# Three transfers of the first query stack go from SyncE's queue to ScalarE's queue

## The chip, the cores and the metric

The kernel runs on all 8 cores of one Trainium2 chip. Each core computes two of the 16 sequences, and no core talks to another. A kernel's time is the device time of its slowest core in microseconds (us); cores 0 to 3 sit on one die, 4 to 7 on the other.

## What is computed

One transformer block with adaptive normalization over x of shape 16 x 512 x 256: causal attention with 16 heads of width 16, then a channel mix over neighbouring tokens. Both branches are gated by rows computed from a condition vector.

```python
mod = (_silu(L0_c) @ L0_wmod).reshape(L0_c.shape[0], 6, 1, -1)
sa, ca, ga, sb, cb, gb = (mod[:, 0], mod[:, 1], mod[:, 2], mod[:, 3], mod[:, 4], mod[:, 5])
ga = (2 * (ga >= 0) - 1) * jnp.maximum(jnp.abs(ga), 0.25)
gb = (2 * (gb >= 0) - 1) * jnp.maximum(jnp.abs(gb), 0.25)
h = _layernorm(x, axis=-1) * (1 + ca) + sa
# attention: qkv = h @ in_proj.T, 16 heads, causal softmax of q k^T / 4, times v, @ out_proj.T
x = x + ga * _L0_attn_ref(h, ...)
h = _layernorm(x, axis=-1) * (1 + cb) + sb
# channel mix: sigmoid(xr @ W_r.T) * (square(relu(xk @ W_k.T)) @ W_v.T), xr and xk mixed from h and its left neighbour
x = x + gb * _L0_ffn_ref(h, ...)
```

## The kernel before

A core has `B = 2` sequences `b` of 512 tokens. Each is worked on in two halves `j` of 256 tokens, so there are four stages `s = 2 * b + j`, the quarters of the core's tokens. Everything is fp32; the matrix products for the scores run on stacked operands.

The whole program is one hand-written list, `SCHEDULE`. Each engine has a table of functions by step name, and `run` walks the list in order and calls the function of each step that is in that engine's table. So a step's place in the list fixes its place on every engine that has a function for it, and within one engine the instructions are executed in that order. Between engines there are only semaphores. Results of TensorE lie in 8 banks (`ring`), which `bank_plan` hands out.

The steps that matter here, for quarter (b, j):

- `load n`: SyncE issues the transfer of an input. `load 6` is `mod2_sb`, 1024 KB of weights; the trace calls its destination `gated_w`, the buffer that it lies in.
- `proj b which j`: TensorE computes the 256 projected query (`which` 0) or key (`which` 1) rows. ScalarE copies the result, rounded to a shorter mantissa, into `pieces` (the high part, counted by `hi_ready`; `pieces` is a view of `post_area`), and VectorE writes the remainder beside it (the low part, counted by `taken["dve"]`).
- `stack b which j`: three transfers bring the parts into the stacked operand `Qs[b]` or `Ks[b]`, where every fourth partition belongs to one part: for q the high part twice and the low part once. Each moves 256 KB inside the core's memory. The first two wait for `hi_ready`, the third for the low part. All three count up `stack_loaded[s][which]`.
- `max s u`: TensorE computes unscaled causal scores of one head pair from `Qs` and `Ks` (L504) and adds the mask (L516), VectorE takes the row maxima (L859, L867). The first step of a stage, `max s 0`, waits until the stacks of all quarters of that sequence up to this one have landed.
- `xn_t b j`: TensorE transposes the normalized tokens (L468), ScalarE applies scale and shift and writes `hT` (L662). `values b j`: TensorE computes the values (L587), ScalarE stores them in `Va` (L673).
- `gate`, `mod 1`: TensorE reads `mod2_sb` (L457, L437).

The piece of the list in which the change lies:

```python
proj 0 1 0; proj 0 0 0; xn_t 0 1; stats1 1 0; norm1 1 0; values 0 0; load 2; proj 0 1 1;
proj 0 0 1; stats1 1 1; stack 0 1 0; stack 0 0 0; values 0 1; load 6; stack 0 0 1; fill 0 1 3; xn_t 1 0; max 0 0;
norm1 1 1; stack 0 1 1; max 0 1; fill 0 1 0; fill 0 1 2; max 0 2; proj 1 1 0; xn_t 1 1; max 0 3-4; gate; mod 1; max 0 5;
fill 1 1 1; stack 1 1 0; max 0 6-7; max 1 0; fill 1 1 3; proj 1 0 0; max_t 0; max 1 1-3; stack 1 0 0; proj 1 1 1;
```

Of the kernel before, what the change touches and what calls it, by code (L numbers as in the profile page):

```python
# [5 lines left out]
P = 128  # L6
# [9 lines left out]
JQ = T // 2  # L16
# [7 lines left out]
BANKS = 8  # L24
NORMS = STAGES + len(CHUNKS)
NORMS_ON_ACT = (2, 3)
QUARTER = P // 4
HP = P // 2
SCALE = 1.0 / D ** 0.5
# [117 lines left out]
def adaln_attention_channel_mix_kernel(nc, x, q_w, k_w, v_w, late_w, small, mod1_w, mod2_w, out):  # L147
    f32, f32r, bf16 = mybir.dt.float32, mybir.dt.float32r, mybir.dt.bfloat16
# [3 lines left out]
    PLAN = bank_plan(ORDER)  # L152
# [3 lines left out]
    proj_at = {step: n for n, step in enumerate(step for step in ORDER if step[0] == "proj")}  # L156
# [4 lines left out]
    with ctx:  # L161
# [90 lines left out]
        FILLS = 4  # L252
# [61 lines left out]
        def difference(e, eng, c):  # L314
# [9 lines left out]
            else:  # L324
# [2 lines left out]
            eng.tensor_tensor(dif[:, :, cols], h2[:, :, 1 + at:1 + at + n], h2[:, :, at:at + n], ALU.subtract)\  # L327
                .then_inc(diff_done[c], 1)

        @block.sync  # L330
        def _(sp):

# [23 lines left out]
                    sp.dma_start(late_sb[:, what - 10, :, :], late_w[:, what - 10, :, :]).then_inc(late_loaded, 16)  # L356

            def stack(b, which, j):

                s = 2 * b + j  # L360
                at = slice(j * JQ, (j + 1) * JQ)
                dst = (Qs, Ks)[which][b]
                sp.wait_ge((q_filled, k_filled)[which][b], FILLS)
                sp.wait_ge(hi_ready, proj_at[("proj", b, which, j)] + 1)
                for k in ((0, 1), (0, 2))[which]:
                    sp.dma_start(dst[k:P:4, :, at].bitcast(f32), pieces[:, s % 2, which, 0, :, :])\
                        .then_inc(stack_loaded[s][which], 16)
                by, n = PLAN[("proj", b, which, j)][2]
                sp.wait_ge(taken[by], n)
                k = (2, 1)[which]  # L370
                sp.dma_start(dst[k:P:4, :, at].bitcast(f32), pieces[:, s % 2, which, 1, :, :])\
                    .then_inc(stack_loaded[s][which], 16)

            def max_t(s):

# [266 lines left out]
        def _(act):  # L642
# [33 lines left out]
            def proj(b, which, j):  # L676
# [3 lines left out]
                if s >= 2:  # L680
                    act.wait_ge(stack_loaded[s - 2][which], STACK)
                fn(pieces[:, s % 2, which, 0, :, :].bitcast(f32r), bankt.rearrange("p (i q) -> p i q", i=SL),  # L682
                   ACT.Copy).then_inc(hi_ready, 1)

            def max_t(s):
                bankt, _ = full_bank("max_t", s)
                if s >= 2:
                    act.wait_ge(m_loaded[s - 2], 16 * 2)
                fn(mT[:, s % 2, 0, :], bankt[0:H, 0:JQ], ACT.Copy, scale=-1.0).then_inc(m1_ready, 1)
# [74 lines left out]
            def norm2(c):  # L764
# [3 lines left out]
                if c > 0:  # L768
                    act.wait_ge(filled, PLAN[("xn2_t", last_user(c))][1])
                normalize(xn2[:, part, :], xin[:, b, tiles, :], STAGES + c, xn2_ready[c])  # L770

            run({"silu": silu, "xn_t": xn_t, "gate": gate,
                 "values": values, "proj": proj, "fill": fill, "max_t": max_t, "score": score, "pv": pv,
                 "attn_t": attn_t, "xn2_t": xn2_t, "key": key, "rec": rec, "norm1": norm1, "norm2": norm2})

        @block.vector
# [323 lines left out]
```

## Time and profile before

| | |
|---|---|
| time, median of 3 runs | 139.05 us (138.73 to 140.05) |
| the profiled execution's own time | 139.46 us |
| its span on the slowest core (core 3) | 137.7 us |
| spans of the 8 cores | 133.3 to 137.7 us |
| busy: TensorE, VectorE, ScalarE, GpSimd | 93%, 71%, 58%, 32% |

The span is the time from the first to the last instruction of a core; the execution's time holds 1.76 us more than the longest of them. The profile below is of core 3 where no other core is named. In it PE is TensorE's matmuls, PEld its weight loads, DVE VectorE, ACT ScalarE, POOL GpSimd, SPq and ACTq the issue of transfers by SyncE and by ScalarE; L504 is line 504 of the kernel. Times in a timeline count from the start of that core's span. An idle time in square brackets names the engine that the profile takes for its end; where several things were waited for, it can be another one, a transfer above all, since transfers are not named there.

### The profile page before, as it was taken

What the parts mean: (1) busy time and instruction counts of PE and PEld (TensorE: products, weight loads), DVE (VectorE), ACT (ScalarE), POOL (GpSimd) and SP (SyncE); (2) the same over time, 40 slices, a digit from 0 to 9 for tenths busy, and PEclk for the clock granted to TensorE, in tenths of its full rate; (3) what the DMA queues carried; (4) which work ended last, traced back from release to release, by engine and by line L of the source; (5) the groups of instructions that cost most, each with busy time, mean ns of one, the idle gap of its engine ahead of it and who ended that gap; (6) DMA issues with size and microseconds to landing.
All of it is one profiled execution on the core that took longest, in us unless ns stands there. A gap on an engine that the chain in (4) does not pass through costs nothing.

```text
span 137.7 us, 3271 instructions; the slowest of 8 cores (133.3 to 137.7 us)
## 1 busy us (share of the span) xinstructions
PE 128.2 (93%) x1292; PEld 95.7 (70%) x1292; DVE 97.9 (71%) x189; ACT 80.1 (58%) x117; POOL 43.4 (32%) x74
## 2 busy tenths in 40 slices
PE   6889899977999989998999899999999999999991
PEld 2258688856677646765666667768778779888981
DVE  6645818895399999958889967726795463586863
ACT  6953465760229345189735944799899743515540
POOL 5493022663004511041320661399251300002000
PEclk9999999996899999999999999999999999999999
DMA  3997597940536400069106100000000000100014
GB/s 93 197 171 228 205 276 248 363 135 30 204 121 186 164 0 0 12 208 301 33 5 124 38 0 5 6 4 5 0 0 5 0 0 0 76 2 5 5 71 152
DMA packets 9870, 12.66 MB, mean 92 GB/s; under 512 B 888, under 2 KB 7552, under 8 KB 9728
## 3 DMA queue, kind: packets, MB, share of 16 engines
q1 hardware_dynamic: 9712, 12.46, 30.3%
q8 instruction: 10, 0.16, 0.5%
q14 instruction: 4, 0.03, 0.1%
q10 hardware_dynamic: 144, 0.00, 0.1%
HBM read 4.98 MB, written 1.05 MB: 44 GB/s over the span
## 4 chain that ended last, share of the span: by engine, by line
PE 70%; DVE 16%; DMA 8%; issue 2%; ACT 2%; POOL 1%; SPq 0%; DVEq 0%; ACTq 0%
PE ring L587 18%; PE ring L561 13%; PE ring L479 9%; DVE rmax L867 9%; PE ring L541 8%; PE ring L504 7%; PE ring L614 5%; DMA mod_sb<-mod_w 4%; DMA xin<-x 4%; DVE rmax L859 3%; PE ring L570 3%; PE ring L516 2%; PE ring L579 2%; PE ring L604 1%; ACT PT L696 1%
## 5 line engine op out<-in xcount | busy, mean ns | idle before, releaser
L696 ACT ACTIVATE PT<-ring 128x1024 f32<-128x1024 f32 x40 | 38.7, 1034 | 2.8 <-PE ring L541 2.6
L867 DVE TENSOR_REDUCE rmax<-ring 128x2 f32<-128x768 f32 (+1 forms) x32 | 32.6, 1085 | 4.1 <-PE ring L516 3.9
L1039 POOL TENSOR_SCALAR_AFFINE_SELECT PT<-PT 128x512 f32<-128x512 f32 (+1 forms) x24 | 19.0, 803 | 37.8 <-ACT PT L696 37.8
L504 PE MATMUL ring<-Ks,Qs 64*128 64x256 f32 (+3 forms) x128 | 20.8, 376 | 3.0 <-DVE rmax L859 1.6
L561 PE MATMUL ring<-PT,Va 128*32 128x256 f32 (+1 forms) x384 | 19.4, 346 | 0.1
L541 PE MATMUL ring<-Qs,Ks 64*128 64x256 f32 (+1 forms) x192 | 18.6, 304 | 0.5 <-ACT PT L696 0.2
L1046 POOL TENSOR_TENSOR rs<-nw,powers 128x2 f32<-128x2 f32 (+1 forms) x9 | 6.4, 711 | 34.4 <-DVE nw L796 34.4
L479 PE MATMUL ring<-hT,qk_sb 128*128 128x256 f32 x64 | 17.0, 418 | 0.2 <-ACT hT L662 0.2
L561 PEld LDWEIGHTS ring<-PT,Va 128*32 128x32 f32 x384 | 12.0, 109 | 6.4 <-ACT PT L696 1.0
L541 PEld LDWEIGHTS ring<-Qs,Ks 64*128 64x128 f32 x192 | 13.2, 186 | 4.0 <-issue 1.9
L504 PEld LDWEIGHTS ring<-Ks,Qs 64*128 64x128 f32 x128 | 11.0, 185 | 7.2 <-issue 4.3
L859 DVE TENSOR_REDUCE rmax<-ring 128x6 f32<-128x768 f32 x16 | 14.6, 949 | 1.5 <-PE ring L516 1.5
L479 PEld LDWEIGHTS ring<-hT,qk_sb 128*128 128x128 f32 x64 | 12.8, 206 | 2.9 <-ACT hT L662 0.7
L682 ACT ACTIVATE post_area<-ring 128x512 fp32r<-128x512 f32 x8 | 4.8, 595 | 14.3 <-PE ring L479 14.3
L516 PE MATMUL ring<-mask_k,mask_q 64*128 64x64 bf16 (+1 forms) x192 | 12.2, 204 | 0.0
L807 DVE TENSOR_SCALAR norm_area<-xin,mv,rs 128x256 f32<-128x256 f32 x12 | 6.3, 564 | 6.8 <-POOL rs L1046 6.8
L920 DVE SCALAR_TENSOR_TENSOR post_area<-post_area,small_sb,h 128x256 f32<-128x256 f32 (+1 forms) x20 | 7.7, 446 | 4.2 <-PE ring L587 2.1
L849 DVE TENSOR_TENSOR post_area<-ring,post_area 128x512 fp32r<-128x512 f32 x8 | 5.4, 687 | 6.9 <-ACT post_area L682 3.5
L705 ACT ACTIVATE oT<-ring 128x512 f32<-128x512 f32 x8 | 4.8, 600 | 8.4 <-PE ring L561 8.4
L516 PEld LDWEIGHTS ring<-mask_k,mask_q 64*128 64x128 bf16 x192 | 5.7, 95 | 4.4 <-issue 1.7
L427 PE MATMUL ring<-aT 128*128 128x512 bf16 x22 | 7.2, 478 | 1.3 <-DVE aT L966 1.3
L738 ACT ACTIVATE post_area<-ring 128x512 f32<-128x512 f32 (+1 forms) x5 | 2.6, 511 | 9.6 <-PE ring L614 9.6
(83 smaller groups left out, 185.1 us busy)
## 6 DMA issues: line engine op xcount, KB each, us to landing
Ks<-post_area SPq DMA_DIRECT2D x12, 256.0 KB, 3.0
Qs<-post_area SPq DMA_DIRECT2D x12, 256.0 KB, 2.7
xin<-x SPq DMA_DIRECT2D x4, 256.0 KB, 5.0
gated_w<-mod_w SPq DMA_DIRECT2D x1, 1024.0 KB, 7.6
late_sb<-late_w SPq DMA_DIRECT2D x4, 256.0 KB, 4.7
out<-post_area SPq DMA_DIRECT2D x3, 256.0 KB, 2.1
mod_sb<-mod_w SPq DMA_DIRECT2D x1, 512.0 KB, 5.9
gate_sb<-gate_rows SPq DMA_DIRECT2D x2, 256.0 KB, 4.5
```

The costliest lines, as they stand in the source:

```text
L427: mm(free_bank(("warm", k)), warm_b[:, 0:P], warm_b[:, :], start=True, stop=True)
L479: last = mm(bankt[:, i * JQ:(i + 1) * JQ], qk_sb[:, which, c, i * P:(i + 1) * P], hT[b][:, c, j * JQ:(j + 1) * JQ], start=(c == 0), stop=( ...
L504: mm(ring[:, banks[par], at:at + w], Qs[b][rows, n, q * P:(q + 1) * P], Ks[b][rows, n, 0:w], start=(at == 0), stop=False, skip_group_check ...
L516: last = mm(diagonal, mask_q[rows, half, :], masks, start=False, stop=True, skip_group_check=True)
L541: last = mm(ring[:, banks[par], at:at + n], Ks[b][rows, NP * o + hh, kb * P:(kb + 1) * P], Qs[b][rows, NP * o + hh, j * JQ + q0:j * JQ + q ...
L561: last = mm(OT[CT * hh:CT * (hh + 1), base + JQ - n:base + JQ], Va[b][:, kb, head_of(par, NP * o + hh), :], PT[:, pt_slot(s, o, v), par, a ...
L587: last = mm(bankt[:, t * E:(t + 1) * E], actT[:, c, t * P:(t + 1) * P], w[:, c, :], start=(c == 0), stop=(c == EC - 1))
L696: fn(PT[:, k % PT_PAIRS, :, :], pair(("score", s, o, v)), ACT.Exp, scale=SCALE).then_inc(taken["act"], 1)
L859: v.tensor_reduce(out=rmax[:, s, :, u:H:PAIRS].rearrange("p t a -> p a t"), in_=banks[:, :, 0:3 * P].rearrange("p a (t k) -> p a t k", t=3 ...
L867: v.tensor_reduce(out=rmax[:, s, qh, n:H:PAIRS], in_=banks[:, :, 0:(qh + 3) * P], axis=AX.X, op=ALU.max)\
L920: last = v.scalar_tensor_tensor(out=dst[:, e, cols], in0=dif[:, e, cols], scalar=mu_sb[:, which, e:e + 1], in1=h2[:, e, at:at + n], op0=AL ...
L1039: g_.affine_select(out=part, in_=part, compare_op=ALU.is_ge, fill=0.0, base=0, pattern=[[0, 2], [0, heads], [1, P]], channel_multiplier=-1 ...
```

## The change

A set `STACKS_ON_ACT` names the stacks that ScalarE issues, here the one of q in the first quarter (b = 0, which = 0, j = 0). The body of SyncE's `stack` becomes a function that both engines call; SyncE leaves that stack out, and ScalarE gets a `stack` function in its table. The list, the waits, the banks and the bytes are the same.

```diff
+STACKS_ON_ACT = ((0, 0, 0),)
...
+        def stack_pieces(e, b, which, j):
+
+            s = 2 * b + j
+            at = slice(j * JQ, (j + 1) * JQ)
+            dst = (Qs, Ks)[which][b]
+            e.wait_ge((q_filled, k_filled)[which][b], FILLS)
+            e.wait_ge(hi_ready, proj_at[("proj", b, which, j)] + 1)
+            for k in ((0, 1), (0, 2))[which]:
+                e.dma_start(dst[k:P:4, :, at].bitcast(f32), pieces[:, s % 2, which, 0, :, :])\
+                    .then_inc(stack_loaded[s][which], 16)
+            by, n = PLAN[("proj", b, which, j)][2]
+            e.wait_ge(taken[by], n)
+            k = (2, 1)[which]
+            e.dma_start(dst[k:P:4, :, at].bitcast(f32), pieces[:, s % 2, which, 1, :, :])\
+                .then_inc(stack_loaded[s][which], 16)
...
             def stack(b, which, j):
...
+                if (b, which, j) not in STACKS_ON_ACT:
+                    stack_pieces(sp, b, which, j)
...
+            def stack(b, which, j):
+                if (b, which, j) in STACKS_ON_ACT:
+                    stack_pieces(act, b, which, j)
...
-                 "values": values, "proj": proj, "fill": fill, "max_t": max_t, "score": score, "pv": pv,
+                 "values": values, "proj": proj, "stack": stack, "fill": fill, "max_t": max_t, "score": score, "pv": pv,
```

SyncE's queue before, from the key stack of the first quarter on (`Ks0` and `Qs0` are the stacks of sequence 0):

```order
L366 DMA Ks0<-post_area 32x8x256 x2
L371 DMA Ks0<-post_area 32x8x256
L366 DMA Qs0<-post_area 32x8x256 x2
L371 DMA Qs0<-post_area 32x8x256
L350 DMA gated_w<-mod2_w 128x2048
L366 DMA Qs0<-post_area 32x8x256 x2
L371 DMA Qs0<-post_area 32x8x256
L366 DMA Ks0<-post_area 32x8x256 x2
L371 DMA Ks0<-post_area 32x8x256
```

The same stretch of SyncE's queue now (L339 and L344 stand for L366 and L371, L367 for L350):

```order
L339 DMA Ks0<-post_area 32x8x256 x2
L344 DMA Ks0<-post_area 32x8x256
L367 DMA gated_w<-mod2_w 128x2048
L339 DMA Qs0<-post_area 32x8x256 x2
L344 DMA Qs0<-post_area 32x8x256
L339 DMA Ks0<-post_area 32x8x256 x2
L344 DMA Ks0<-post_area 32x8x256
L392 DMA gate_rows<-gr 4x128 x2
```

The first group for `Qs0`, that of the first quarter, is gone, and the 1024 KB load follows the key stack directly; the second group for `Qs0` is the second quarter's.

ScalarE before, from the values of the first quarter (`values 0 0`) on; the two `post_area` rows are the high parts of k and q of the second quarter:

```order
L673 ACTIVATE Va0<-ring 128x32x16
L682 ACTIVATE post_area<-ring 128x512 x2
L673 ACTIVATE Va0<-ring 128x32x16
L662 ACTIVATE hT1<-ring,modc 128x256 x2
L755 ACTIVATE norm_area<-xin,nm,rs 128x256 x2
```

ScalarE now:

```order
L678 ACTIVATE Va0<-ring 128x32x16
L687 ACTIVATE post_area<-ring 128x512 x2
L339 DMA Qs0<-post_area 32x8x256 x2
L344 DMA Qs0<-post_area 32x8x256
L678 ACTIVATE Va0<-ring 128x32x16
L667 ACTIVATE hT1<-ring,modc 128x256 x2
```

The three transfers for `Qs0` stand behind the high parts of the second quarter (`proj 0 1 1` and `proj 0 0 1`) and ahead of `values 0 1` and of `hT1`, the transposed tokens of the third quarter.

## Rows read from the trace of the kernel before

**Rows 1.** Page, core 3: busy time, granted clock in slices, chain by engine.
```profile
PE 128.2 (93%) x1292; PEld 95.7 (70%) x1292; DVE 97.9 (71%) x189; ACT 80.1 (58%) x117; POOL 43.4 (32%) x74
...
PEclk9999999996899999999999999999999999999999
...
PE 70%; DVE 16%; DMA 8%; issue 2%; ACT 2%; POOL 1%; SPq 0%; DVEq 0%; ACTq 0%
```

**Rows 2.** All cores: span, mean granted TensorE clock (four of them).
```profile
core 1: 133.7 us, clock 0.997
core 2: 136.7 us, clock 0.985
core 3: 137.7 us, clock 0.988
...
core 6: 135.5 us, clock 1.000
```

**Rows 3.** Timeline, SyncE's queue, core 3: start, length (us), line, what, count.
```profile
17.41 0.61 SPq L371 DMA_DIRECT2D Qs<-post_area  x1
18.07 0.61 SPq L350 DMA_DIRECT2D gated_w<-mod_w  x1
21.18 1.25 SPq L366 DMA_DIRECT2D Qs<-post_area  x2
22.48 0.70 SPq L371 DMA_DIRECT2D Qs<-post_area  x1
...
25.49 0.95 SPq L371 DMA_DIRECT2D Ks<-post_area  x1
```

**Rows 4.** us to landing (last): issues at 17.41, 18.07, 21.18, 22.48, 25.49.
```profile
Qs<-post_area SPq DMA_DIRECT2D x1, 256.0 KB, 2.8
...
gated_w<-mod_w SPq DMA_DIRECT2D x1, 1024.0 KB, 7.6
...
Qs<-post_area SPq DMA_DIRECT2D x1, 256.0 KB, 4.9
...
Qs<-post_area SPq DMA_DIRECT2D x1, 256.0 KB, 6.8
...
Ks<-post_area SPq DMA_DIRECT2D x1, 256.0 KB, 5.9
```

**Rows 5.** Timeline, TensorE, core 3: start, length, form, idle before.
```profile
22.57 0.49 PE L504 MATMUL ring<-Ks,Qs 64*128 64x128 f32 x4
...
31.68 0.45 PE L504 MATMUL ring<-Ks,Qs 64*128 64x384 f32 x2 [1.48 <-DVE rmax L859]
...
32.12 3.68 PE L479 MATMUL ring<-hT,qk_sb 128*128 128x256 f32 x8
```

**Rows 6.** Timeline, ScalarE, core 3, 11 to 36 us.
```profile
20.51 0.60 ACT L682 ACTIVATE post_area<-ring 128x512 fp32r<-128x512 f32 x1 [0.25 <-PE ring L479]
...
22.73 1.02 ACT L662 ACTIVATE hT<-ring,modc 128x256 f32<-128x256 f32 x2
```

**Rows 7.** Timeline, TensorE, core 1, 20 to 38 us.
```profile
28.77 0.42 PE L504 MATMUL ring<-Ks,Qs 64*128 64x384 f32 x2
...
31.34 0.50 PE L504 MATMUL ring<-Ks,Qs 64*128 64x512 f32 x2
```

**Rows 8.** Timeline, TensorE, core 2, 20 to 38 us.
```profile
30.15 0.54 PE L504 MATMUL ring<-Ks,Qs 64*128 64x384 f32 x2 [1.20 <-DVE rmax L859]
...
34.37 0.50 PE L504 MATMUL ring<-Ks,Qs 64*128 64x512 f32 x2
```

**Rows 9.** By stretch, core 2; last three: clock, DMA share, GB/s.
```profile
28.00:29.00 1.00, 0.95 (x16) 0.70 (x16) 1.00 (x3) 0.91 (x1) 0.91 (x2) 1.00 0.07 24
```

**Rows 10.** Busy time by stretch, core 3, same columns.
```profile
26.00:28.00 2.00, 2.00 (x48) 1.65 (x50) 1.32 (x2) 1.51 (x4) 0.49 (x1) 1.00 1.09 366
...
32.00:34.00 2.00, 2.00 (x11) 1.59 (x10) 1.06 (x2) 0.00 (x0) 0.40 (x1) 0.55 0.05 10
```

**Rows 11.** Timeline, TensorE, core 6, 20 to 38 us.
```profile
30.90 0.44 PE L504 MATMUL ring<-Ks,Qs 64*128 64x384 f32 x2 [0.36 <-DVE rmax L859]
```

More of the change, by code:

```diff
@@ L358, in stack @@
             def stack(b, which, j):
[L360 to L372, printed above, removed]
+                if (b, which, j) not in STACKS_ON_ACT:
+                    stack_pieces(sp, b, which, j)
             def max_t(s):
```

## The prediction, made before the changed kernel had run

> **What bounds the kernel now.** The page comes first: TensorE is busy for 93% of the span and holds 70% of the chain that ended last, VectorE 16% [rows 1]. All engines work through one fixed order, so a wait of TensorE early in the program is kept unless VectorE or a transfer had slack to give back later. That this holds can be read by setting two cores side by side. Cores 1 and 2 run level up to the end of `max 0 7`. Then core 1 starts `max 1 0` at 28.77 us and core 2 only at 30.15, 1.38 us later, and by the next `max` step the distance is 34.37 - 31.34 = 3.03 us [rows 7, 8]. Their spans differ by 3.0 us [rows 2]. So what is lost near 30 us arrives at the end undiminished, one for one.
>
> That comparison also explains what core 3, the slowest, loses there. In core 2 one of the 16 transfer engines alone is still moving data between 28 and 29 us (a DMA share of 0.07 is one sixteenth) [rows 9]: the second quarter's key stack has a straggler, and `max 1 0` waits for it, not for the VectorE line named in brackets. In core 3 the last transfer of that stack is issued at 25.49 and lands 5.9 us later, at 31.39; TensorE starts at 31.68, 0.29 us behind it [rows 3 to 5]. TensorE's idle time there is 1.48 us in core 3, 1.20 in core 2 and 0.36 in core 6 [rows 5, 8, 11]; against core 1, which has none, core 2 lost 1.38, so I add 0.2 to each and count a loss of 1.68 in core 3 and 0.56 in core 6. In core 3 the granted clock is then 0.55 of full for 32 to 34 us, which is mostly 1.2 GHz instead of 2.4 [rows 10], and the next projection takes 3.68 us [rows 5]. From core 2 against core 1 the price of such a fall is 3.03 - 1.38 = 1.65 us. Core 6, which idled only 0.36 us, shows a mean clock of 1.000 [rows 2, 11].
>
> **What the change moves: SyncE.** Three issues of some 0.62 us leave SyncE's queue; the last began at 17.41 and the 1024 KB load behind it at 18.07 [rows 3]. That load starts some 1.9 us earlier. The q and k stacks of the second quarter behind it cannot be issued earlier, since they wait for ScalarE's high part, ready at 20.51 + 0.60 = 21.11; SyncE issues q's at 21.18 as before [rows 3, 6].
>
> **What it moves: ScalarE, the term that decides.** In ScalarE's order the three transfers stand behind the high part of `proj 0 0 1`. They need only the first quarter's parts, but ScalarE reaches them at 21.11, and no wait of their own matters by then. With the lengths that SyncE's twin group has, the third goes out 22.48 - 21.18 = 1.30 us after the first, at 22.41, where it went at 17.41 before [rows 3, 6]: 5.0 us later. Before, it landed at 17.41 + 2.8 = 20.2 us, and TensorE took up `max 0 0` at 22.57 [rows 3 to 5]: a slack of 2.4 us, which is overdrawn.
>
> When it lands now is not in the trace, and is bounded by rows. From below: 2.8 us, as with little traffic beside it, so 25.2 us. From above: 6.8 us, the slowest of the second quarter's q stack behind the big load [rows 4], so 29.2. In between there is a count of bytes: from 21.1 on, ScalarE's three transfers and SyncE's three of the second quarter are under way together, 6 x 256 KB = 1.57 MB; at 366 GB/s, what core 3 moved with all its transfer engines busy [rows 10], that is 4.3 us. An issue takes 0.6 us itself [rows 3], so the last data is through at 21.1 + 0.6 + 4.3 = 26.0 at the earliest, a latency of 3.6. The first q transfer of that crowd took 4.9 before, part of the big load still ahead of it [rows 4]. Between the two, nearer to the measured one, I take 4.5: landed at 26.9, TensorE at it 0.3 us later, at 27.2. **The new stall is 27.2 - 22.57 = 4.6 us**, from 2.9 (25.2 + 0.3) to 6.9 (29.2 + 0.3).
>
> TensorE then stands idle three times as long as where its clock fell before. I therefore charge the fall here too: 1.65 us. Its cover is thin: `max 0 0` to `max 0 2` are paced by VectorE and partly hide the half clock, but `proj 1 1 0` follows, and VectorE and ScalarE both need its result before the next maxima. Hence nothing is taken off.
>
> ScalarE itself loses about 1.9 us for three issues. Behind them stand `values 0 1` and the `hT` of `xn_t 1 0`, which began at 22.73 [rows 6] and would now begin near 23.5. Its first user, `proj 1 1 0`, comes after `max 0 2` and so after the stall: no cost. If the stall were not there, about 0.6 us of it would show.
>
> **What it gives back.** From the stall on the engines' demands come 6 us later, while the second quarter's key stack is issued where it was, by about 26 us, and its straggler (5.9 us) is in by some 32, against a need at about 36. So the wait at `max 1 0` goes, with 1.68 us in core 3 and 0.56 in core 6, and in core 3 the old fall of the clock goes with it, 1.65. The big load has its users in `gate`, after the stall, and gives nothing.
>
> **The sum.** Core 3: 4.6 + 1.65 - 1.68 - 1.65 = +2.9, so 137.7 becomes 140.6. Core 6 had only 0.56 to give back: 4.6 + 1.65 - 0.56 = +5.7, and 135.5 becomes 141.2. The slowest core is now core 6 or one like it, 141.2 against 137.7: +3.5. The execution's time had 1.76 us beside the span, so 139.46 becomes 143.0; against the median of the runs, 139.05, I forecast **142.6 us**. The kernel pays for all cores nearly alike what before only some paid.
>
> **The rule that speaks for the other side.** The page DMA: Bandwidth & Descriptors of the Trainium skill, section "Issuing engines are not separate DMA queues", says that transfers issued by several engines interleave on the same 16 DMA engines, and that issuing from more than one saves only the issuing sequencer's time. By that rule the change would be SyncE's 1.9 us and nothing more, the first rival below; the order on ScalarE is what it does not look at. That SyncE's and ScalarE's transfers share the engines is how I counted the bytes above; no row here shows it for two large groups at once, and were they apart, the latency would be the 2.8 of the lower bound.
>
> **The rivals.**
> - Faster: the three transfers land before 22.57 after all, and the big load's early start lets the slow transfer engine catch up, so that the key stack no longer delays `max 1 0`. This decides if ScalarE's issues go out by about 19.4 (22.57 less 2.8 and 0.3). Then every core looks like core 1 or 6: 135.5 - 0.56 = 134.9 against 137.7, so 136.3 us. For it: the parts were there when SyncE issued, by 17.41 [rows 3]. Against it: ScalarE's order, in which they stand behind work that ends at 21.11. Chance 0.05.
> - No change: the stall is at its short end, 2.9 us, and the clock doesn't fall for it or the fall is hidden behind the maxima. Core 6: 135.5 + 2.9 - 0.56 = 137.8, so 139.1 us. Against it: shorter idle times than this came with a fall. Chance 0.07.
> - Short stall with the fall: 137.8 + 1.65 = 139.5, so 140.8 us; 140.3 if ScalarE's issues don't wait for the last copy to finish but go out as it begins, 0.6 us earlier. Chance 0.12.
> - Long stall: the third transfer meets the slow engine as the second quarter's did, 6.8 us: stall 6.9, so 144.9 us; or the half clock holds twice as long after so long an idle time, another 1.65, so 144.3. Chance 0.14.
> - The forecast's own case, landing after 3.8 to 5.8 us: 141.9 to 143.9 us, the latency less or more than 4.5 by 0.7 and 1.3. Chance 0.62.
>
> **Range and chances.** No change of 1% or less (1.4 us) can be told by a measurement of this kernel. Below the range I leave the first two rivals, 0.12; it begins at 140.4, with the short stall, and ends at 145.1, just above the long one, with a little left over. Faster by over 1%: the first rival, 0.05. Within 1%: the second and a little of the third, 0.08. Slower by over 1%: 0.87.
>
> **What the profile of the changed kernel would show.** The issues of `Qs` on ScalarE's queue from about 21.1 us, after the second high part; 1024 KB issued by SyncE near 16.1; TensorE idle for some 4.6 us ahead of the first L504 in every core; a granted clock of half for the work behind it, also in cores 1 and 6; no idle time ahead of `max 1 0` and full clock in the projection that follows it; the spans of the cores closer together. I am wrong if the issues stand near 15 us, if they land within 3 us although the other group is under way, or if the distance between stall and end is not kept, because VectorE or ScalarE catch up behind it.

## The result and the profile after

The changed kernel takes 145.47 us (median of 4 runs) against 139.50 for the kernel before in the same session: a ratio of 1.049 (95% interval 1.045 to 1.054). The spans of the eight cores are 5.8 us longer in the mean. The forecast was 142.6 us with a range up to 145.1: the direction was right, the size was not, and the measured time lies outside the range. One of the four runs, at 157.13 us, was disturbed (the cores of one die had mean clocks of 0.81 to 0.85 and spans of 153 us and more); such runs are in the medians given below and in no ratio.

The page now shows core 5, the slowest. In the two slices of PEclk that read 5 and in a third one later the clock is at half speed, and DMA holds 11% of the chain:

```profile
PE 131.6 (92%) x1292; PEld 98.2 (68%) x1292; DVE 97.8 (68%) x189; ACT 80.2 (56%) x117; POOL 43.5 (30%) x74
...
PEclk9999999559999999999658999999999999999999
...
PE 64%; DVE 16%; DMA 11%; ACT 4%; issue 2%; POOL 0%; SPq 0%; ACTq 0%; DVEq 0%
```

These answer to [rows 1]. All cores, where [rows 2] had spans from 133.3 to 137.7 us:

```profile
core 3: 141.2 us, clock 0.974
core 4: 141.0 us, clock 0.988
core 5: 143.7 us, clock 0.953
core 6: 142.8 us, clock 0.975
```

The timeline of ScalarE in core 5 (start, length, line and tile, count):

```profile
18.02 1.15 ACT L687 ACTIVATE post_area<-ring 128x512 fp32r<-128x512 f32 x2
18.64 1.32 ACTq L339 DMA_DIRECT2D Qs<-post_area  x2
20.00 1.19 ACTq L344 DMA_DIRECT2D Qs<-post_area  x1
```

and that of SyncE's queue, same core:

```profile
14.10 0.60 SPq L367 DMA_DIRECT2D gated_w<-mod_w  x1
19.25 1.93 SPq L339 DMA_DIRECT2D Qs<-post_area  x2
```

The last number of a transfer's row is its time from issue to landing, here of ScalarE's third transfer and of the big load:

```profile
Qs<-post_area ACTq DMA_DIRECT2D x1, 256.0 KB, 5.4
...
gated_w<-mod_w SPq DMA_DIRECT2D x1, 1024.0 KB, 5.4
```

The third transfer goes out at 20.00 and lands at 25.4, where in core 3 before it went out at 17.41 and took 2.8 [rows 3, 4]. TensorE in core 5 shows what follows:

```profile
20.10 0.60 PE L473 MATMUL ring<-ident,norm_area 128*128 128x128 f32 x4
25.44 0.80 PE L509 MATMUL ring<-Ks,Qs 64*128 64x128 f32 x4 [4.74 <-DMA Qs<-post_area]
...
27.95 3.78 PE L484 MATMUL ring<-hT,qk_sb 128*128 128x256 f32 x8
...
35.79 0.42 PE L509 MATMUL ring<-Ks,Qs 64*128 64x384 f32 x2
...
68.84 0.45 PE L509 MATMUL ring<-Ks,Qs 64*128 64x384 f32 x2 [1.09 <-DMA Ks<-post_area]
```

A new idle time stands ahead of the first scores, the same in kind in all eight cores. Its bracket names a transfer: other than is said ahead of the prediction, a view can name one. The projection behind it takes 3.78 us as the one behind the old wait did [rows 5], and at 35.79, `max 1 0`, the old wait is gone. In core 6 the idle time is longest:

```profile
27.81 0.80 PE L509 MATMUL ring<-Ks,Qs 64*128 64x128 f32 x4 [5.61 <-DMA Qs<-post_area]
```

The clock of core 5 in stretches (third number from the right), where [rows 10] had 0.55 for one stretch only:

```profile
26.00:28.00 2.00, 2.00 (x23) 1.59 (x21) 1.48 (x3) 0.36 (x1) 0.00 (x0) 0.50 0.43 152
28.00:30.00 2.00, 2.00 (x7) 1.64 (x6) 1.27 (x2) 0.73 (x2) 0.00 (x0) 0.50 0.00 0
...
70.00:72.00 2.00, 2.00 (x19) 1.46 (x17) 1.62 (x3) 1.70 (x2) 0.83 (x1) 0.50 0.10 37
```

**The split used from here on.** A core's span is cut in four: *ready*, the time at which TensorE could begin `max 0 0` (the start of the transposes ahead of it and their 0.53 us); *stall*, from there to the start of `max 0 0`; *segment*, from there to the start of `max 1 1`, in which the old wait, the gate and the clock's falls lie; and *rest*, to the end. Mean over eight cores, lowest and highest in brackets:

| | ready | stall | segment | rest | mean span | slowest |
|---|---|---|---|---|---|---|
| before | 21.86 | 0 | 11.98 (9.99 to 13.38) | 102.06 (101.75 to 102.36) | 135.9 | 137.7 |
| changed | 21.52 | 5.04 (4.65 to 5.68) | 12.40 (11.58 to 13.00) | 102.77 (101.97 to 105.34) | 141.7 | 143.7 |

The mean core thus loses 5.04 + 0.42 + 0.71 - 0.34 = 5.8 us. A segment of 9.99 us is one with no wait and full clock: cores 1 and 7 had it before, no core has it now.

### The profile page after: what moved, and what is told of

Same layout as the page of the kernel before. It is cut to its first block, busy times and chain, and to the rows that moved or that the text cites. A ratio compares the mean times of both kernels' runs of the same rounds, so it can differ in the third digit from the quotient of the medians.

```text
span 143.7 us, 3271 instructions; the slowest of 8 cores (140.4 to 143.7 us)
## 1 busy us (share of the span) xinstructions
PE 131.6 (92%) x1292; PEld 98.2 (68%) x1292; DVE 97.8 (68%) x189; ACT 80.2 (56%) x117; POOL 43.5 (30%) x74
## 4 chain that ended last, share of the span: by engine, by line
PE 64%; DVE 16%; DMA 11%; ACT 4%; issue 2%; POOL 0%; SPq 0%; ACTq 0%; DVEq 0%
PE ring L592 13%; PE ring L566 13%; DVE rmax L876 9%; PE ring L546 8%; PE ring L484 8%; PE ring L509 7%; PE ring L619 5%; DMA Qs<-post_area 4%; DMA mod_sb<-mod_w 3%; DMA Ks<-post_area 2%; PE ring L575 2%; PE ring L521 2%; DVE post_area L858 2%; DVE rmax L868 2%; PE ring L584 2%
## 5 line engine op out<-in xcount | busy, mean ns | idle before, releaser
L509 PE MATMUL ring<-Ks,Qs 64*128 64x256 f32 (+3 forms) x128 | 22.4, 401 | 6.5 <-DMA Qs<-post_area 4.7
L566 PE MATMUL ring<-PT,Va 128*32 128x256 f32 (+1 forms) x384 | 20.7, 363 | 0.1
L546 PE MATMUL ring<-Qs,Ks 64*128 64x256 f32 (+1 forms) x192 | 19.5, 313 | 0.8 <-DMA Qs<-mT 0.4
L509 PEld LDWEIGHTS ring<-Ks,Qs 64*128 64x128 f32 x128 | 12.2, 204 | 10.4 <-DMA Qs<-post_area 5.0
L566 PEld LDWEIGHTS ring<-PT,Va 128*32 128x32 f32 x384 | 12.5, 114 | 7.4 <-issue 1.8
L546 PEld LDWEIGHTS ring<-Qs,Ks 64*128 64x128 f32 x192 | 13.9, 193 | 4.4 <-issue 1.9
L521 PE MATMUL ring<-mask_k,mask_q 64*128 64x64 bf16 (+1 forms) x192 | 13.0, 214 | 0.0
L521 PEld LDWEIGHTS ring<-mask_k,mask_q 64*128 64x128 bf16 x192 | 6.2, 101 | 4.9 <-issue 2.6
L720 ACT ACTIVATE Ks<-kpat 128x1024 fp32r<-128x1024 f32 x8 | 8.0, 1045 | 0.0
```

The lines of the kernel that those rows point to most:

```text
L509: mm(ring[:, banks[par], at:at + w], Qs[b][rows, n, q * P:(q + 1) * P], Ks[b][rows, n, 0:w], start=(at == 0), stop=False, skip_group_check ...
L521: last = mm(diagonal, mask_q[rows, half, :], masks, start=False, stop=True, skip_group_check=True)
L546: last = mm(ring[:, banks[par], at:at + n], Ks[b][rows, NP * o + hh, kb * P:(kb + 1) * P], Qs[b][rows, NP * o + hh, j * JQ + q0:j * JQ + q ...
L566: last = mm(OT[CT * hh:CT * (hh + 1), base + JQ - n:base + JQ], Va[b][:, kb, head_of(par, NP * o + hh), :], PT[:, pt_slot(s, o, v), par, a ...
L720: fn(Ks[b][:, 2 * part:2 * part + 2, :], kpat[:, :].unsqueeze(2).to_broadcast([P, 2, T]), ACT.Copy)\
```

## Experiments

"Before" in a line of results is the kernel before, run beside it on the same chip. The times of different sessions are not compared with each other.

### Where the lateness comes from

**The issues earlier in ScalarE's order**, behind the transposed tokens of the second quarter, where the third transfer's data is ready:

```diff
+                if (b, j) == (0, 1):          # ScalarE's xn_t
+                    stack_pieces(act, 0, 0, 0)
...
-                 "values": values, "proj": proj, "stack": stack, "fill": fill, ...
+                 "values": values, "proj": proj, "fill": fill, ...
```

> The changed kernel, with ScalarE's three issues moved up in its own order, from behind the high part of proj 0 0 1 to behind the hT of xn_t 0 1, where ScalarE sat idle; SyncE's queue is that of the changed kernel. Theory A (the place in ScalarE's order makes the loss): the third transfer goes out by about 17.7 us and lands by about 20.5 to 21, no stall ahead of max 0 0, no fall of the clock there; the load of 1024 KB still starts 2 us earlier than in the kernel before, so the wait at max 1 0 may shrink too: span of the slowest core 135 to 137.7, ratio to the kernel before 0.975 to 1.00. Theory B (a second queue beside SyncE's is itself what slows the transfers, or issues on ScalarE cost it time that counts): a stall of 2 us or more remains, ratio 1.02 or more.

Measured: 144.82 us against 139.18 before; 143.78 and 144.12 us in the two runs that may be compared, against 137.51 to 139.18. The stall did not go: 3.25 us in the mean (0.78 to 4.36). In core 3 the issues left at 15.30, 16.02 and 16.80, long before TensorE needed them, and TensorE still waited (one row of its timeline, then the landings of the load issued at 15.96 and of the third transfer):

```profile
26.83 0.80 PE L509 MATMUL ring<-Ks,Qs 64*128 64x128 f32 x4 [4.29 <-DMA Qs<-post_area]
```

```profile
gated_w<-mod_w SPq DMA_DIRECT2D x1, 1024.0 KB, 8.1
...
Qs<-post_area ACTq DMA_DIRECT2D x1, 256.0 KB, 10.0
```

A transfer of 256 KB took 10.0 us, longer than the 1024 KB beside it; in the other cores it took 7.5 to 10.0. So ScalarE's order alone is not the cause. The new theory: the big load on SyncE's queue, in rows of 8 KB, takes the transfer engines from the stack on ScalarE's queue, in rows of 1 KB.

**All issues on SyncE, the first q stack late:**

```diff
+                if (b, which, j) == (0, 0, 0):
+                    sp.wait_ge(hi_ready, proj_at[("proj", 0, 0, 1)] + 1)
...
-stack 0 1 0; stack 0 0 0; values 0 1; load 6; stack 0 0 1;
+stack 0 1 0; load 6; stack 0 0 0; values 0 1; stack 0 0 1;
```

> The kernel before, all issues on SyncE, but q's stack of the first quarter is held back to where ScalarE reached it: behind the 1024 KB load and until the high part of proj 0 0 1 is there; the second quarter's q stack follows behind it in the same queue. Theory A (lateness of the issue): nearly the same loss as the changed kernel, less what sharing the transfer engines cost: third issue 1.3 us after the first, landing after 2.8 to 3.5 us instead of 5.4 to 6.3, stall 2.5 to 3.5 us, ratio 1.02 to 1.04. Theory B (the second queue): no loss or under 1 us, ratio under 1.01.

Measured: 143.26 us, ratio 1.039 (1.027 to 1.050); stall 3.56 (2.95 to 4.83). Lateness and the load's early start on one queue, with ScalarE out of it, make most of the loss, so most of it needs no second queue. The third transfer took 2.6 to 5.2 us, the longest in core 2, with nothing issued shortly ahead of it but its own group and the load:

```profile
Qs<-post_area SPq DMA_DIRECT2D x1, 256.0 KB, 5.2
```

In the changed kernel the stall is 1.5 us longer; there the second quarter's q stack travels beside it and not behind it, which the next experiment takes by itself.

**The changed kernel, SyncE's second q stack held back until the first has landed:**

```diff
+                if (b, which, j) == (0, 0, 1):
+                    sp.wait_ge(stack_loaded[0][0], STACK)
```

> The changed kernel, but SyncE holds the second quarter's q stack back until the first quarter's, issued by ScalarE, has landed; so ScalarE's three transfers have the transfer engines for themselves. Theory A: latency of the third falls from 5.4 to 6.3 us to 2.8 to 3.2, stall 2.3 to 3.0 us instead of 4.7 to 5.7; with it the clock's fall may be the single one (1.6 us) instead of the long one (up to 3.0): ratio 1.015 to 1.03. If ScalarE's queue is slow by itself: latency stays above 4.5, ratio near 1.05.

Measured: 143.4 us, ratio 1.038 (1.028 to 1.049); stall 3.48 (2.37 to 4.25). Latency and stall came out longer than expected: the third transfer landed 2.6 to 5.0 us after its issue. And the latency does not say all: in core 0 it was 2.6 us, but the pair of issues ahead of it took 2.85 us instead of 1.32, so that the third left late. The load, issued at 14.31 and under way until 21.9, was still there. A row of ScalarE's timeline, and a stretch of core 0 (last three: clock, DMA share, GB/s):

```profile
18.88 2.85 ACTq L339 DMA_DIRECT2D Qs<-post_area  x2
...
21.00:22.00 1.00, 0.00 (x0) 0.00 (x0) 0.35 (x3) 0.00 (x0) 0.53 (x1) 1.00 0.07 24
```

The pair ended at 21.73, and from 21 us on a share of 0.07, one transfer engine of 16, was all that moved data. So the engines need not be full for an issue to stretch, and a latency counted from the issue alone hides part of the time. Why the issue waited is not shown.

### What the clock takes

**Work for TensorE in the stall:** 20 matmuls of 512 columns on zeros, ahead of the waits of `max 0 0`, their result unused.

```diff
+                for _ in range({(0, 0): 20}.get((s, u), 0)):
+                    mm(free_bank(("max", s, u)), warm_b[:, 0:P], warm_b[:, :], start=True, stop=True)
```

> The changed kernel, with 20 matmuls on zeros (128 x 512, bf16) put into the stall, ahead of TensorE's wait for the stacks at max 0 0; their results are overwritten. Nothing else moves. They keep TensorE busy for about 4.3 us of the 4.7 to 5.7. Theory A (the clock's fall costs 1.6 to 3.0 us on top of the stall): from max 0 0 to max 1 1 every core takes about 10.0 us, as core 1 did before, instead of 11.6 to 13.0; slowest core 139.5 to 141, ratio 1.02 to 1.03. Theory B (the half clock is hidden by VectorE's pace and the loss is the stall alone): no change against the changed kernel, ratio near 1.05.

Measured: 143.02 us, ratio 1.041. Its interval, 1.012 to 1.070 from two runs, holds the changed kernel's 1.049 too, so the time alone shows no gain; the reading rests on the segment. From *ready* to `max 0 0` it takes nearly as long as before, 5.20 us (4.41 to 5.67), but the segment shrinks from 12.40 to 10.42 (9.98 to 11.11), and to 9.98 or 9.99 in all of cores 4 to 7. Core 4, its span and its TensorE:

```profile
core 4: 140.1 us, clock 1.000
```

```profile
21.96 4.48 PE L498 MATMUL ring<-aT 128*128 128x512 bf16 x20
27.72 0.50 PE L511 MATMUL ring<-Ks,Qs 64*128 64x128 f32 x4 [1.27 <-DMA Qs<-post_area]
```

In cores 0 to 3 a part of it ran at 0.81 of full clock, which comes up again below, so I take 9.99 as the segment without a fall. Its price after the stall is then 12.40 - 9.99 = 2.4 us in the mean, and core by core 1.6 us in cores 2 and 4, 2.0 to 3.0 in the others. The long price belongs to a longer half clock. In core 4 of the changed kernel the clock is back before 32 us (the 0.81 in the second row is the mean of half and full clock in that stretch):

```profile
28.00:30.00 2.00, 2.00 (x16) 1.61 (x15) 2.00 (x4) 1.09 (x2) 0.00 (x0) 0.50 0.50 177
30.00:32.00 2.00, 2.00 (x10) 1.64 (x10) 0.48 (x1) 0.04 (x1) 0.00 (x0) 0.81 0.00 0
```

In all it lasts 3.4 us in cores 2 and 4, as it did before, and 6.8 us in the six others, after idle times of the same length (4.65 to 5.68 us). What decides between the two lengths was not found. The idle time shifts the odds: in two runs further down, after 3.7 to 4.1 us three cores fell for 3.4 us and five for 6.8, and after 2.1 to 2.5 us four did not fall, three fell for 3.4 us and one for 6.8.

**The same in the kernel before, six such matmuls ahead of `max 1 0`:** the table of counts is `{(1, 0): 6}`.

> The kernel before with 6 matmuls on zeros (128 x 512, bf16, about 1.3 us in all) put ahead of TensorE's wait at max 1 0, results overwritten. It prices the fall of the clock there. If a fall costs 1.65 us (core 2 against core 1): the cores that waited 1.2 to 1.5 us take about 11.4 to 11.7 us from max 0 0 to max 1 1 instead of 12.9 to 13.4, and the cores that did not wait pay 1.3 us more than their 9.99; slowest core 136 to 136.5, ratio about 0.988. If the half clock cost nothing beyond the wait: ratio 1.00.

Measured: 139.09 us, ratio 1.008 (1.004 to 1.012). No core's clock falls to half there, and every core's segment lies at 11.53 to 12.14 instead of 9.99 to 13.38: the six matmuls cost 1.54 us also where nothing was to be saved. A fall can be bought off only where idle time is certain. That holds for the stall, not for the old wait.

### The load against the stacks

**Early issue, load held until the stack has landed:** the first experiment, and in SyncE's `load`

```diff
+                if what == 6:
+                    sp.wait_ge(stack_loaded[0][0], STACK)
```

> ScalarE issues q's first stack early, as in the first experiment, but SyncE holds the 1024 KB load back until that stack has landed. Theory C (formed after the first experiment, in which the third transfer went out at 16.8 us and landed 10.0 us later: the big load, started beside it from the other queue, takes the transfer engines, and only the order of one queue had kept the stack ahead of it): the third transfer lands after 2.5 to 3.5 us, by about 20.5, no stall ahead of max 0 0, and what remains is the wait at max 1 0 for stacks that now stand behind a later load: ratio 0.98 to 1.01. Theory B (ScalarE's queue is slow by itself): landing after more than 5 us again and ratio 1.03 or more.

Measured: 141.89 us, ratio 1.029 (1.019 to 1.040). The third transfer lands after 3.2 to 5.8 us and the stall is gone (0.07), which shows that in the first experiment the load made it. But the load, now issued at 21.59 (core 0), collides with the next stacks; the second quarter's key stack, issued at 25.86, took

```profile
Ks<-post_area SPq DMA_DIRECT2D x1, 256.0 KB, 6.9
```

and `max 1 0` waits longer than it ever did before, in core 0 by

```profile
33.03 0.69 PE L511 MATMUL ring<-Ks,Qs 64*128 64x384 f32 x2 [2.58 <-DVE rmax L872]
```

with a half clock behind it: a segment of 15.56 there, 12.90 in the mean.

**Early issue, load in eight transfers whose rows are 1 KB too:**

```diff
-                    sp.dma_start(mod2_sb, mod2_w).then_inc(mod2_loaded, 16)
+                    for c in range(EC):
+                        for h in range(4):
+                            cols = slice(h * 4 * E // 4, (h + 1) * 4 * E // 4)
+                            sp.dma_start(mod2_sb[:, c, cols], mod2_w[:, c, cols]).then_inc(mod2_loaded, 16)
```

Its users wait for 16 * 8 in place of 16.

> The early issue on ScalarE again and the big load at once, as in the first experiment, but the load in 8 transfers whose rows are 1 KB per partition, as long as those of the stacks, instead of one with rows of 8 KB. Theory C in its narrow form (engines take turns between the queues piece by piece, so that 8 KB pieces leave the 1 KB pieces about a ninth of the engines): with equal pieces the stack gets about half, and its third transfer lands some 4.5 to 6 us after issue, by about 22 to 22.5; stall 0 to 1 us, ratio 0.98 to 1.01. If the piece size doesn't matter and the load from the main memory is merely ahead: landing after 9 to 10 us again, ratio near 1.04.

Measured: 138.7 us, ratio 1.005 (1.001 to 1.009); stall 0.49 (0 to 1.62). The third transfer now takes 7.7 us in core 0 and 4.8 in core 5, where it took up to 10.0 beside the single load. The edit changes two things, the rows and the time over which the load is issued (5.9 us in core 0), so the transfer's own time does not tell them apart. What each queue moved while both had work does. Of the rows below (queue, packets, MB, share of the engines), q1 is SyncE's queue and q10 ScalarE's; the first two are core 3 of the first experiment from 20 to 23 us, the last two core 0 of this one from 17 to 22 us:

```profile
q1 hardware_dynamic: 106, 0.87, 84.1%
q10 hardware_dynamic: 56, 0.06, 5.4%
...
q1 hardware_dynamic: 753, 0.69, 64.7%
q10 hardware_dynamic: 700, 0.67, 40.5%
```

Beside 8 KB rows the stack got 0.06 MB of 0.93, beside 1 KB rows half. Row length against row length is what the stack on the other queue lost by. The page DMA: Bandwidth & Descriptors of the Trainium skill, section "Queues, rings and completion order", says that each transfer engine takes turns between the queue rows that have work, a whole packet from one before the next. By that, packets made of 8 KB rows would win most of the bandwidth against packets of 1 KB rows; the four rows agree with it, though they do not show the single turns.

**The changed kernel with the load in short rows:** the same edit without the early issue.

> The changed kernel with one difference: the 1024 KB load goes as 8 transfers with rows of 1 KB instead of one with rows of 8 KB. It asks how much of the changed kernel's stall is the big load's, which in the core with the longest stall landed only 7.7 us after its issue. Theory C: with equal pieces ScalarE's third transfer lands 4.0 to 5.0 us after issue instead of 5.4 to 6.3, the stall is 3.5 to 4.5 us; ratio 1.03 to 1.04. If the load was through before and the stall is late issue and the other q stack alone: as the changed kernel, stall 4.7 to 5.7, ratio 1.05.

Measured: 147.72 us against 138.85 before; stall 6.90 (5.69 to 8.81). This is worse: the load in eight pieces takes 4.8 us to issue in core 5 and lands at 23.0, so it is still under way when the late stack comes at 18.86; the single load had landed at 19.5.

**The kernel before with the load in four transfers of 2 KB rows** (`range(2)` in place of `range(4)`, and `// 2` for `// 4` in `cols`):

> The kernel before, all on SyncE, with the 1024 KB load as 4 transfers with rows of 2 KB. In one queue the stacks behind it are served in order whatever the rows' length, unless the slow transfer engine owes its lag to the 8 KB rows. If it does: the wait at max 1 0 shrinks below 0.5 us in most cores, no fall of the clock there, ratio 0.975 to 0.99. If the load only has to be through first: as before, ratio 1.00.

Measured: 139.87 us, ratio 1.006 (1.002 to 1.010); segment 11.54 instead of 11.98, and the time no better. On one queue the shorter rows gain nothing here.

**The changed kernel with the second q stack held back and the load in short rows:**

> The changed kernel with both companions of ScalarE's transfers taken away: the 1024 KB load in rows of 1 KB, and SyncE's second q stack held back until the first has landed. What stays is the lateness of the issue. The third transfer should be issued 1.3 us after the first and land 2.6 to 3.2 us later, a stall of 2.0 to 2.6 us in all cores, with one fall of the clock: ratio 1.01 to 1.025. A stall above 3 us would mean that something else slows ScalarE's transfers.

Measured: 145.95 us, ratio 1.053 (1.048 to 1.058); stall 4.48, landings of 4.0 to 6.5 us. The expectation was missed: short rows do not help a late stack, they prolong the load into it. What helps is a load that is not there.

### The load taken away, and the sum of the stall

**The kernel before, the load behind the second quarter's stacks,** its users behind `max 1 3` and, in a second form, behind `score 0 1 0`. Only the list is edited, here the second form:

```diff
-proj 0 0 1; stats1 1 1; stack 0 1 0; stack 0 0 0; values 0 1; load 6; stack 0 0 1;
+proj 0 0 1; stats1 1 1; stack 0 1 0; stack 0 0 0; values 0 1; stack 0 0 1;
...
-norm1 1 1; stack 0 1 1; max 0 1;   ...   max 0 3-4; gate; mod 1; max 0 5;
+norm1 1 1; stack 0 1 1; load 6; max 0 1;   ...   max 0 3-4; max 0 5;
...
-score 0 1 0; max 1 8-10;
+score 0 1 0; gate; mod 1; max 1 8-10;
```

> The kernel before with the big load moved behind both stacks of the second quarter in SyncE's queue, and its users gate and mod 1 moved from behind max 0 4 to behind max 1 3. All issues stay on SyncE. If the wait at max 1 0 and the fall of the clock behind it come from the big load ahead of these stacks: the stacks land by about 27 us, max 1 0 starts without idle time in all cores, all of them take about 10.0 us from max 0 0 to max 1 1, slowest core 134.5 to 135.5, ratio 0.975 to 0.985. If the straggling transfer engine is slow without the load too: ratio 1.00.

> The kernel before with the big load behind the second quarter's stacks, as in the eighth experiment, but gate and mod 1 moved further, behind score 0 1 0, where VectorE's maxima set the pace and TensorE has idle time. There the wait at max 1 0 was gone in all cores, and what it gave was lost again behind it: from max 1 1 to the end 103.0 to 103.7 us instead of 101.8 to 102.4. If that loss is the exposed work of gate and mod 1 (about 0.9 us of TensorE), it goes here: stretch from max 0 0 to max 1 1 about 10 us, rest about 102.2, slowest core 134.5 to 135.5, ratio 0.98 to 0.99, faster than both kernels. If the loss has another source: ratio 1.00 again.

Measured: 138.52 us, ratio 1.001 (0.997 to 1.005), and 138.47 us, ratio 0.996 (0.992 to 1.000). The segments fall to 10.44 and 10.27, so most of the wait at `max 1 0` and of the falls behind it was the load's doing; the rest grows to 103.27 and 103.17, the gate's own work moved there among it. In the second form the rest is 102.4 us in cores 2 and 3, which kept full clock throughout, and 103.0 to 104.0 in the six others, all of which ran some stretch at 0.81. The time stays.

**The changed kernel with the load moved away so:**

> The changed kernel with the 1024 KB load put behind both stacks of the second quarter, and gate and mod 1 late, as in the twelfth experiment: nothing but the second q stack runs beside ScalarE's three transfers. If the load had a share in the changed kernel's stall (its last part landed at 19.5 to 23.3 us, beside the stack): the third transfer is issued 1.3 us after the first and lands after 3.6 to 4.5 us, stall 3.0 to 4.0 us instead of 4.7 to 5.7, ratio 1.03 to 1.04. If it had none: stall about 5 us, ratio 1.045.

**And with the second q stack held back besides:**

> The same with SyncE's second q stack held back until ScalarE's has landed: ScalarE's three late transfers run alone. Then only the lateness is left: landing after 2.6 to 2.8 us, about 4.1 us after the first issue; the first issue stands some 1.4 to 2.0 us ahead of the time at which TensorE is ready, so a stall of 2.1 to 2.7 us in all cores. Ratio 1.015 to 1.03. A landing above 3.2 us would leave something unexplained.

Measured: 143.72 us, ratio 1.033 (1.024 to 1.043), stall 3.93 (3.72 to 4.11); and 140.79 us, ratio 1.013 (1.007 to 1.019), stall 2.27 (2.10 to 2.47). Core 7 in the first, TensorE's row and a stretch behind it:

```profile
26.03 0.80 PE L509 MATMUL ring<-Ks,Qs 64*128 64x128 f32 x4 [3.71 <-DMA Qs<-post_area]
```

```profile
26.00:28.00 2.00, 1.97 (x20) 1.79 (x20) 0.90 (x2) 0.00 (x0) 1.07 (x2) 0.50 1.00 342
```

Core 7 in the second, the same, and the third transfer's landing:

```profile
25.59 0.50 PE L511 MATMUL ring<-Ks,Qs 64*128 64x128 f32 x4 [2.20 <-DMA Qs<-post_area]
```

```profile
26.00:28.00 2.00, 2.00 (x27) 1.72 (x26) 1.75 (x3) 0.62 (x2) 2.00 (x3) 1.00 0.60 205
```

```profile
Qs<-post_area ACTq DMA_DIRECT2D x1, 256.0 KB, 2.7
```

With nothing beside it the transfer takes 2.6 to 2.7 us in all cores, as it took 2.8 in core 3 before the change [rows 4], and the stall that is left is the place in ScalarE's order. So the mean stall of 5.04 us comes apart: 5.04 - 3.93 = **1.1 us the big load**, 3.93 - 2.27 = **1.7 us the second quarter's q stack beside it**, **2.3 us lateness**. The middle term can be read a second time with the load present: 5.04 - 3.48 = 1.6. Each term is the difference of two profiled executions, in the mean of eight cores.

**Early issue and the load moved away:**

> ScalarE issues q's first stack early, as in the first experiment, and the big load stands behind the second quarter's stacks, as in the twelfth. Theory C: with the load out of the way the early issue on ScalarE lands in 2.6 to 3.6 us, no stall, no wait at max 1 0: as the twelfth experiment, ratio to the kernel before 0.985 to 1.00; its first stack is in some 2 us earlier than there, but nobody waits for it. If the early issue alone is harmful: stall again and ratio above 1.02.

Measured: 136.82 us, ratio 0.984 (0.978 to 0.989); in the profiled execution, which took 138.65 us because core 1 was late ahead of `max 0 0`, no stall, and in all eight cores a segment of 9.78 at full clock. It was the only version that beat the kernel before by over 1%, so it was taken again, on another chip, beside the one that moves the load alone:

> The kernel of the twelfth experiment again (all issues on SyncE, the big load behind the second quarter's stacks, gate and mod 1 late), on the same chip as the next run. If the load's place is what makes the version faster: ratio 0.98 to 0.99, as the next run; a stretch from max 0 0 to max 1 1 of 9.8 us wherever the clock stays full.

> The kernel with the early issue on ScalarE added to it, again. If the early issue has no part: within 0.5% of the previous run. If it has one (the stack lands some 1.5 us before it is needed, which may save cores whose margin was thin): at least 1% faster than the previous run.

Measured: 138.61 us, ratio 1.003 (0.999 to 1.006), without the early issue; 138.71 us, ratio 1.001 (0.998 to 1.005), with it. The gain did not repeat, and the early issue has no part of its own there. The profiles of both show cores 4 to 7 at 0.81 of full clock for 15 us, from 18 to 21 us on, and segments of 10.75 there; cores 0 to 3 show it for 6 us. Core 7 of the first:

```profile
24.00:26.00 2.00, 2.00 (x9) 1.72 (x9) 1.84 (x4) 1.09 (x2) 2.00 (x4) 0.81 0.99 341
```

The mean clocks that each execution left show that the two sessions did not run under the same conditions. In the session of the 136.82 us every core of that version had 0.988 or more in all six executions. In the later one cores 4 to 7 had at most 0.979 in 45 of 47 executions, those of the kernel before among them. The later session thus shows no gain with the clock reduced, and does not refute 1.6% without that. So no version is shown to be faster in both, and the 1.6% rests on one session on one chip. What brings the 0.81 stays open; it was seen in kernels of both kinds.

## Why the prediction was wrong

**The direction and its mechanism: right.** The slowest core waits for the q stack as was said: issues behind the high parts, TensorE idle ahead of the first L509 in every core, no wait at `max 1 0`, half clock behind the stall also in cores 1 and 6. That the issues cost by their place alone was confirmed (stall 2.3 us with nothing beside them).

**The place in time: off by 0.6 us, to the good.** I had ScalarE issue at the end of the second high part. It begins to issue 0.06 us after that copy has begun, in all eight cores (in core 5 the copy ends at 18.02 + 1.15 = 19.17 and the first issue begins at 18.64), which the prediction had only as an aside in the rival of the short stall.

**The latency of 4.5 us: the first term mis-sized.** It was 5.4 us in core 5 and 6.3 in core 6, where the third issue itself took 1.1 to 1.2 us instead of 0.6. The count of bytes left out the big load, of which the prediction said that its early start "gives nothing". In core 6 it was issued at 15.57 and took 7.7 us, to 23.2, so it was still under way when the stack left at 20.14; it costs the mean stall 1.1 us. The mean stall was 5.04 for 4.6, and 5.68 in core 6. This error and the 0.6 above partly cancel.

**The fall of the clock, "1.65 us" once: the step that failed.** The price was read from core 2, which had idled 1.2 us [rows 7, 8], and carried to cores that idle 5; I had noticed the longer idle time and charged it in a rival only. Measured by the segments, it is 1.6 to 3.0 us, 2.4 in the mean and 2.9 in core 5. The statement that this is "a fall" also took one for certain: core 5 fell a second time, after the wait for the fourth quarter's key stack (1.09 us, at 68.84), and its rest is 105.34 us where the other seven have 101.97 to 102.72. That wait of some 0.6 to 1.1 us is in the cores before too, with no fall.

**The slowest of eight.** I added mean-like terms to core 6 and got 141.2 us. Core 6 came to 142.8: stall 5.68 for 4.6, fall 2.6 for 1.65, 0.4 elsewhere the other way. The time is the slowest core's, 143.7, one in which a late fall of about 2.9 us came on top of the early one. That late fall was not needed for the time: in another run, of 145.48 us, the slowest core reached 143.7 with a mean clock of 0.976, that of a core with one long fall. Each term's upper end, not its middle, was the one to sum for eight cores that all pay: 5.7 + 3.0 against 4.6 + 1.65 alone is 2.4 us of the 2.9 us that were missing to 145.5, though in the profiled execution no core had both upper ends.

**The rivals.** The long one named both mechanisms, each by itself, at 144.9 or 144.3 us: a stall of 6.9, or the half clock for twice as long. What came was a little of the first in every core and the second in six of eight. The faster rival fails on the Trainium skill's rule that it rested on (DMA: Bandwidth & Descriptors, "Issuing engines are not separate DMA queues"): its first half, that all issuing engines share the same transfer engines, holds here and is the 1.7 and 1.1 us above; its second half, that only issue time is saved, does not hold here, where the kernel became 4.9% slower: a stack that SyncE's queue sent ahead of the load now competes with it or comes behind it.

## What to carry to other kernels

Moving an issue to another queue moves three things at once: its place behind that engine's work, what it travels beside, and what the old queue now starts earlier; price each, and leave out none because its own data is not urgent. A short-rowed transfer must be ahead of a long-rowed load, not beside it on another queue. Where every core pays an uncertain term, look to its upper end and not its middle, since the slowest core sets the time; and charge a clock's fall by its longer form when the idle time is longer than the one it was read from.

## What the hardware did that I had not expected

- A 256 KB transfer in rows of 1 KB beside a 1024 KB load in rows of 8 KB on another queue took 7.5 to 10.0 us; alone it took 2.6 to 2.7, and beside the same load in rows of 1 KB 4.8 to 7.7.
- The issue itself stretches while other transfers are under way: a pair of issues took 1.32 us or, in core 0 of the third experiment, 2.85, the end of it with one transfer engine of 16 busy.
- ScalarE begins to issue transfers 0.06 us after the start of the copy ahead of them (0.06 to 0.19 in the first experiment), not behind its end.
- An idle time of 2.20 us of TensorE was followed by full clock in core 7 of the run without load and neighbour, one of 3.71 us in the same core by half clock; one of 1.09 us in core 5 of the changed kernel by half clock too. In that same run without load and neighbour all cores idled 2.10 to 2.47 us, and segments of 9.78 us in cores 4 to 7 stand against 11.4 to 12.7 in cores 0 to 3. The length of the idle time alone does not decide.
- Stretches at 0.81 of full clock came in some executions and not in others, and by pairs of cores. In the second form of the kernel before with the load moved, cores 0 and 1 had it from 21 to 36 us while cores 2 and 3 of the same die kept full clock; core 1, then core 2:

```profile
26.00:28.00 2.00, 1.68 (x27) 1.39 (x26) 1.74 (x3) 2.00 (x5) 0.32 (x1) 0.81 1.06 147
...
26.00:28.00 2.00, 2.00 (x29) 1.52 (x27) 1.31 (x3) 1.75 (x4) 1.66 (x2) 1.00 1.18 291
```

The page TensorE: Matmul & The Clock Gate of the Trainium skill, section "Seeing it yourself", names a limiter that takes a die to 13/16 when three of its cores run dense matmuls; 13/16 is 0.8125, and the trace agrees in the number. That a whole die is taken agrees with cores 4 to 7 of the two last runs, and not with the rows above.
